# Reciprocal roots by Newton steps on VectorE, variances laid out by tiles, and the copy of the pairs' sums moved to VectorE in the causal attention

### What is the reference?

```python
def _layernorm(x, axis=-1, eps=1e-05):
    m = jnp.mean(x, axis=axis, keepdims=True)
    v = jnp.var(x, axis=axis, keepdims=True)
    return (x - m) / jnp.sqrt(v + eps)
...
x = x + _layernorm(_L0_attn_ref(_layernorm(x), ...))   # causal attention, 16 heads of 8
x = x + _layernorm(_L0_ffn_ref(_layernorm(x), ...))    # 16 experts, top 2
x = x + _layernorm(_L1_attn_ref(_layernorm(x), ...))   # attention without a mask
x = x + _layernorm(_L1_ffn_ref(_layernorm(x), ...))    # three blocks, as below
...
# one block of the last branch (three of them)
y = _qlora_linear(h, ...)
mu = jnp.mean(y, axis=-1, keepdims=True)
var = jnp.mean(jnp.square(y - mu), axis=-1, keepdims=True)
y = (y - mu) * jax.lax.rsqrt(var + EPS) * g + b
y = jax.nn.gelu(y, approximate=False)
h = _qlora_linear(y, ...) + h
```

### Which lines change?

The norms no longer take a root on ScalarE. VectorE finds 1/sqrt(v + eps) itself: a first guess by a shift and a subtraction on the bits, and three Newton steps of three dependent operations. In the three blocks the variances come out as 128 x 128 (row j*8 and on for tile j, by a sliding window of a matrix with eight columns of 1/128), the same steps run on that tile, and TensorE spreads it tile by tile. In the causal attention VectorE copies the sums of pair p-1 behind its second unit of maxima of pair p+2 for all but the last three pairs; its loop over the pairs is written out.

```diff
+ROOT_BITS = float(0x5F3759DF)
+ROOT_STEPS = 3
+TR = P // RT
...
+                s.by_dve = PAIRS - 3
...
-            def deviation(act, nm, it):
-
-                act.wait_ge(nm.var_ready.handle, nm.var_ready.at(it, 1))
-                act.activation(sd[:], var[:], ACT.Sqrt, bias=eps_col[:]).then_inc(nm.sd_ready.handle, 1)
...
-                        if kt == 1 and p:
+                        if kt == 1 and p and not (at.causal and p - 1 < at.by_dve):
                             take_sums(p - 1)
...
-                        if (p, kt) in norms:
-                            deviation(act, norms[p, kt], 0)
...
-            attention_exp(act, at1, {(PAIRS - 2, 3): pj1.norm, (PAIRS - 1, 3): nM})
+            attention_exp(act, at1)
...
-                    act.wait_ge(f_var.handle, f_var.at(it, k + 1))
-                    act.activation(sdc, bank[4], ACT.Sqrt, bias=eps_col[:]).then_inc(f_sd.handle, 1)
...
-                dve.scalar_tensor_tensor(var[:], mdif[:], 0.25, v1[:], ALU.mult, ALU.add).then_inc(nm.var_ready.handle, 1)
-                dve.wait_ge(nm.sd_ready.handle, nm.sd_ready.at(it, 1))
-                link(dve.reciprocal(rstd[:], sd[:]))
+                link(dve.scalar_tensor_tensor(var[:], mdif[:], 0.25, v1[:], ALU.mult, ALU.add))
                 linked()
+                link(dve.tensor_scalar(halved[:], var[:].bitcast(i32), 1, None, ALU.logical_shift_right))
+                link(dve.tensor_scalar(m2[:], var[:], -0.5, None, ALU.mult))
+                linked()
+                link(dve.tensor_scalar(rstd[:].bitcast(i32), halved[:], -1.0, ROOT_BITS, ALU.mult, ALU.add))
+                linked()
+                for _ in range(ROOT_STEPS):
+                    link(dve.tensor_tensor(v1[:], rstd[:], rstd[:], ALU.mult))
+                    linked()
+                    link(dve.tensor_tensor(v1[:], v1[:], m2[:], ALU.mult))
+                    linked()
+                    link(dve.scalar_tensor_tensor(rstd[:], v1[:], 1.5, rstd[:], ALU.add, ALU.mult))
+                    linked()
...
+            def reciprocal_root(dve, src, chain, it, before):
+                # eps added to the bank's 128 x 128, then the same eleven operations on fvar, fbits, fneg, fsqr, froot
...
+                def take_sums(p):
+
+                    if p < 0:
+                        return
+                    dve.wait_ge(at.pv_done.handle, at.pv_done.at(p, TB))
+                    s = at.ctx_stored[p % 2]
+                    dve.wait_ge(s.handle, s.at(p // 2, 0))
+                    dve.tensor_copy(cst[p % 2][:], pv).then_inc(at.ctx_evac.handle, 1)
...
+                        if at.causal and i == 1:
+                            take_sums(it * RING + u - 3)
...
-                with dve.Fori(0, PAIRS // RING - 1) as it:
+                for it in range(PAIRS // RING - 1):
...
-                    dve.wait_ge(f_sd.handle, f_sd.at(it, k + 1))
-                    for half in (slice(0, CW // 2), slice(CW // 2, CW)):
-                        dve.reciprocal(rsc[:, half], sdc[:, half]).then_inc(f_rs.handle, 1)
+                    dve.wait_ge(f_var.handle, f_var.at(it, k + 1))
+                    reciprocal_root(dve, bank[4][:, 0:P], f_root, it, k * ROOT_CHAIN)
...
-                    q = P // CH
                     for u in range(CH):
                         pe.wait_ge(f_sq.handle, ev(f_sq, k, u))
-                        last = pe.matmul(bank[4][u * q:(u + 1) * q, :], mean_mat[:, 0:q], sq[:, cols(u)], start=True, stop=True,
-                                         tile_position=(0, u * q))
+                        for j in range(4 * u, 4 * u + 4):
+                            last = pe.matmul(bank[4][:, 0:P], rows_of[:, P - (j + 1) * TR:2 * P - (j + 1) * TR], sq[:, tok(j)],
+                                             start=j == 0, stop=j == RT - 1)
                     last.then_inc(f_var.handle, 1)
-                    for h, half in enumerate((slice(0, CW // 2), slice(CW // 2, CW))):
-                        pe.wait_ge(f_rs.handle, f_rs.at(it, 2 * k + h + 1))
-                        for u in range(CH):
-
-                            last = pe.matmul(bank[u][:, half], ident[:, u * q:u * q + 1].to_broadcast([P, P]), rsc[:, half],
+                    pe.wait_ge(f_root.handle, f_root.at(it, (k + 1) * ROOT_CHAIN))
+                    for u in range(CH):
+                        for j in range(4 * u, 4 * u + 4):
+                            last = pe.matmul(bank[u][:, inchunk(j)], ident[:, j * TR:j * TR + 1].to_broadcast([P, P]), froot[:],
                                              start=True, stop=True)
-                            if h:
-                                last.then_inc(f_spread.handle, 1)
+                        last.then_inc(f_spread.handle, 1)
```

### What does the profiler show before the change?

How to read it: one execution, slowest core, us unless ns; L and a number is a source line. 1 busy time by engine, 2 the same in 40 slices (tenths; PEclk the granted TensorE clock), 3 DMA queues, 4 the chain that set the end, 5 groups by cost and what they waited for, 6 DMA issues and landing times. The chain is left out here.

```text
span 1764.9 us, 37023 instructions
## 1 busy us (share of the span) xinstructions
PE 1499.3 (85%) x14368; PEld 613.8 (35%) x14376; DVE 1345.6 (76%) x1941; ACT 1160.4 (66%) x2324; POOL 313.5 (18%) x672
## 2 busy tenths in 40 slices
PE   3479999999999798569955899999999999998655
PEld 2245555555554443334430222222222222313323
DVE  4758888888885445744477899999999999934766
ACT  4428888888886222432240899999999999865353
POOL 4402232222221000200020021121211212210000
PEclk9659999999997899769975899999999999957878
DMA  4331111111210100230004011110110111001000
GB/s 95 116 100 35 40 42 37 36 40 47 60 48 6 51 0 1 35 65 9 1 14 59 13 33 26 27 32 24 32 28 25 45 37 42 23 4 51 24 0 24
DMA packets 103315, 62.90 MB, mean 36 GB/s; under 512 B 73408, under 2 KB 79632, under 8 KB 103152
## 3 DMA queue, kind: packets, MB, share of 16 engines
q1 hardware_dynamic: 91760, 52.73, 11.8%
q0 software_dynamic: 9808, 6.66, 1.9%
q10 hardware_dynamic: 1584, 1.26, 0.3%
HBM read 39.84 MB, written 19.92 MB: 34 GB/s over the span
## 5 line engine op out<-in xcount | busy, mean ns | idle before, releaser
L928 DVE TENSOR_REDUCE negm<-wide 128x1 f32<-128x1024 f32 (+3 forms) x896 | 942.2, 1107 | 108.8 <-PE wide L1118 81.0
L686 ACT ACTIVATE Pr<-bank 128x512 f32<-128x512 f32 (+3 forms) x1792 | 895.0, 554 | 134.1 <-PE bank L1170 67.0
L1192 PE MATMUL bank<-Pr,Vop 128*32 128x256 f32 (+1 forms) x6912 | 561.9, 386 | 25.7 <-ACT cst L694 25.5
L1138 PE MATMUL wide<-Kop,Qop 48*128 48x512 bf16 (+3 forms) x1792 | 527.1, 373 | 46.6 <-DVE negm L928 39.3
L1170 PE MATMUL bank<-Qop,Kop 51*128 51x512 bf16 (+3 forms) x1984 | 548.4, 350 | 18.7 <-ACT Pr L686 11.6
L1170 PEld LDWEIGHTS bank<-Qop,Kop 51*128 51x128 bf16 x1984 | 139.3, 94 | 353.4 <-ACT Pr L686 273.0
L1192 PEld LDWEIGHTS bank<-Pr,Vop 128*32 128x32 f32 x6912 | 143.8, 109 | 271.2 <-issue 135.1
L571 POOL DMA_DIRECT2D ctxT<-cst x256 | 140.2, 560 | 188.3 <-ACT cst L694 186.8
L1138 PEld LDWEIGHTS wide<-Kop,Qop 48*128 48x128 bf16 x1792 | 118.8, 94 | 91.7 <-DVE negm L928 65.7
L541 POOL TENSOR_TENSOR mp<-negm,nought 128x16 bf16<-128x16 f32 x64 | 13.8, 215 | 722.5 <-DVE negm L928 722.5
L1118 PE MATMUL bank<-corner,corner_eye 64*128 64x64 bf16 x1024 | 110.2, 192 | 0.0
(11 more groups left out here) (214 smaller groups left out, 1413.6 us busy)
## 6 DMA issues: line engine op xcount, KB each, us to landing
ctxT<-cst POOLq DMA_DIRECT2D x256, 18.0 KB, 2.1
scr_0q<-parts SPq DMA_DIRECT2D x4, 768.0 KB, 3.9
scr_0k<-parts SPq DMA_DIRECT2D x4, 768.0 KB, 5.3
Qop<-scr_0q SPq DMA_DIRECT2D x64, 48.0 KB
Kop<-scr_0k SPq DMA_DIRECT2D x64, 48.0 KB
parts<-ctxT SPq DMA_DIRECT2D x12, 256.0 KB, 3.3
parts<-rden SPq DMA_DIRECT2D x12, 256.0 KB, 3.5
scr_1q<-parts SPq DMA_DIRECT2D x64, 48.0 KB, 2.2
```

What stands on the lines that cost most here:

```text
L686: act.activation(by_head(Pr[kt % 4])[:, a, c:c + n], at.bank[e][:, 0:n], ACT.Exp)\
L928: dve.tensor_reduce(negm[u % 2][:, heads[0]:heads[-1] + 1, qt], src, AX.X, ALU.max, negate=True)\
L1138: last = pe.matmul(w[:, 0:m], Qop[u][rows, tok(qt)], Kop[u][rows, c:c + m], start=True, stop=not diag)
L1192: last = pe.matmul(pv[32 * k:32 * k + 32, lo * P:hi * P], Vop[u][:, kt, a, :], by_head(Pr[kt % 4])[:, a, c:c + (hi - lo) * P], start=kt == ...
```

### How long did it take before?

| | before |
|---|---|
| median of the runs | 1766.75 us |
| profiled execution, time and span | 1766.75 us, 1764.9 us |
| TensorE matmuls, busy | 1499.3 us (85%) |
| VectorE busy | 1345.6 us (76%) |
| ScalarE busy | 1160.4 us (66%) |
| ScalarE table loads at the norms' roots | 10, 1283 ns each |
| table loads before the blocks' roots / before their GELUs | 5 / 6, 1283 ns each |
| table loads before exponentials | 6, 1283 ns each |
| copy of the sums on ScalarE | 64, 619 ns each |
| causal attention, 250 to 600 us: VectorE's maxima, busy and idle before them | 230.9 us, 48.8 us |
| the same stretch: ScalarE's exponentials, busy and idle before them | 238.8 us, 65.8 us |

### Did it help?

Slower: a run takes 2.7% more time than it did.

| | before | after |
|---|---|---|
| median | 1764.6 us (4 runs, 1761.09 to 1767.39) | 1811.97 us (4 runs, 1810.17 to 1813.89) |
| span of the profiled execution | 1764.9 us | 1808.4 us |
| TensorE matmuls, busy | 1499.3 us | 1500.1 us |
| VectorE busy | 1345.6 us | 1393.7 us |
| ScalarE busy | 1160.4 us | 1105.2 us |

The ratio is 1.027, with a 95% interval of 1.0251 to 1.0289. I had forecast 1781 us with a range up to 1796. ScalarE did get 55 us lighter and VectorE 48 us heavier; TensorE did no more work, but waited more.

A forecast was written before the change was run, and what follows sets the result against it. Outside the attentions one chain over all engines was taken to bound the kernel, inside the causal attention TensorE. Terms of +20, +11, -8 and -8 us were summed to +15 us: 1781 us, 80% range 1760 to 1796.

The forecast's parts named there:

- the sums: Causal attention, copy moved to VectorE: half of TensorE's 14 us wait for ScalarE's copy counted as gained, -8 us.
- The attentions' ends: Four roots with table loads leave ScalarE's row of exponentials, 2.9 us each, about three quarters counted: -8 us.
- The norms: Eleven dependent steps replace ScalarE's root and the reciprocal: 1.65 us more for each of 12 norms, +20 us.
- The blocks: From last square to spread, 4.7 us instead of 2.9: +1.8 us in each of six blocks, +11 us.
- The variance products: In each changed block, about 0.9 us of the last tiles' products pass behind the last square.
- The reciprocal: In each old block, its first half takes 0.88 us, half of 1.76, before the spread.
- The twelve dependent steps on 128 elements: In each changed block, the steps following the variances, estimated at 0.31 us each.
- The rival: ScalarE's queue holds TensorE at causal pairs' heads: 0.62 us off 29 pairs, -18 us; kernel about 1755 us; faster 0.20.
- The rival's other half: At the attentions' ends, the roots had also stood waiting for their variances: -25 us.

### Why was the prediction wrong?

The direction was right; the size was not: +15 us forecast, +47 measured.

**The main cause is where VectorE's copy of the pairs' sums stands.** Putting the copy back on ScalarE, and nothing else, took the kernel from 1811.97 to 1774.91 us; moving it alone in the kernel before cost 38.1 us; leaving it on VectorE, one reduction earlier, gave 1779.65 us. The copy waits behind a second reduction of 1024 elements that does not concern it. TensorE's standstill at each causal pair's head grew from 0.55 to 1.21 us, and the plain pair from 13.62 to 14.35 us. In ten of the 28 pairs between VectorE's copies TensorE's granted clock fell to half (1.2 GHz) right behind the standstill, and such a pair took 15.8 us.

The step of the prediction that failed is the one on the sums. I read that TensorE waited 0.47 us a pair for ScalarE's copy, said that VectorE's stands behind a reduction of 1.1 us and adds 0.7 us of work, and counted half of the wait as a gain: -8 us. The measured term is +37. (Its small sizes were off too: the 10.9 us lie in 20 pairs, 0.54 us each, and half of 14 is 7, so the terms add up to +16.) Three things were wrong in it:

- I had the numbers for the wait and did not lay them out in time. In the kernel before, the old pair's last weighing ends at 409.88 us. VectorE has begun two reductions of 1024 elements at 408.71 and is through with them at about 411.0; a copy of 0.68 us would end near 411.7, where ScalarE's ended at 411.00. That makes the standstill of 0.55 us about 1.2, an estimate from these rows. The changed kernel has 1.21. Done that way, the term is a loss before any run.
- I counted the wait for ScalarE's copy as a gain without asking what a copy holds up on VectorE. With the copy behind the first reduction TensorE waited for it 0.10 us instead of 0.47, but the next reduction, now behind the copy, freed TensorE's bank for the maxima 0.47 us later, and the pair took 13.70 us against 13.61. Neither place on VectorE gained anything.
- I left the clock out. It added 14.7 us to the 20.4 of the waits. The wait is 1.2 us in the ten long pairs and in the others alike, so its length alone doesn't decide, and the kernel with the copy moved alone has the same waits and lost the clock in ten pairs of which only two are the same. What picks them stays open.

**The attentions' ends.** I forecast -8 us, three quarters of four stops, for taking four roots, with table loads to and fro, out of ScalarE's exponentials. The stop itself was exact (2.91 us, with two table loads in it), but the term was mis-sized: -30.3 us with that part alone. It went by the stops and left out the clock: behind the first stop in the second attention, which left TensorE idle for 2.50 us, the clock was at half for the 48 us that followed. Without the roots it stayed at full speed there. ScalarE's regular waits of 0.89 us for TensorE in those pairs were to be seen in the profile before, and so was the clock of 0.50; I had not looked at that stretch. The Trainium skill, "ScalarE: Activation LUTs", section on what a table load costs, gives 1283 ns for the load and about 1380 ns more for a drain, 2.66 us for every switch to a different set. The load agrees (1283 ns), but between the load's end and the next activation lie 0.01 us here, so the trace's 2.91 us for a root with two switches stands and not twice 2.66.

**The norms.** +20 us forecast, +22.1 measured. This step was right: from the variance to the shift and scale it went from 0.84 us (1753.18 to 1754.02 in the chain before) to 2.59 (1794.92 to 1797.51 in the timeline after), in steps of 0.21 us. That is 1.75 us a norm, 21 us in twelve.

**The blocks.** +11 us forecast, +16.3 (two profiled executions) to +19.7 or +20.5 (medians) measured with the six new blocks taken out. Two terms were mis-sized, one of them hidden by the other:

- The variance products. I counted 0.9 us behind the last square, for four products of sixteen. In fact all sixteen follow the last layer's matmuls in TensorE's queue and take 3.58 us in a row, 2.9 us of it behind the last square. The old four were 32 columns wide and ran beside each other: four of 1.2 us each (two records of 0.6) in 1.90 us. The Trainium skill, "TensorE: Matmul & The Clock Gate", part 3 on packing small matmuls, says that products at different tile positions run concurrently in the array; the trace agrees, with 1.90 us against 3.58 for the same columns. Giving up the stripes gave up that concurrency.
- The reciprocal. I took the chain's 1.76 us for both halves; it was the first half alone (two took 3.37 us). The spread had started 3.84 us behind the last square, not 2.9, which is 0.9 us a block in the change's favour.

The twelve dependent steps on 128 elements took 3.91 us, 0.33 each; I had 0.31.

**The rival.** I had written that the kernel would end faster if ScalarE's queue held TensorE at the heads of the causal pairs, so that the copy's whole 0.62 us came off each. TensorE did wait there for ScalarE's copy, 0.54 us in the kernel before, but no time came off: with VectorE copying behind its first reduction another wait of nearly the same size took its place. Whether the pair would be shorter with neither is not shown. The rival's other half, that the roots at the ends had stood waiting for their variances, was wrong: each of the four began 0.01 us behind its table load. That its -25 us lies near the measured -30.3 is luck; the clock made the difference.

### What carries over to other kernels?

Before moving an instruction to another engine, write down when its input is ready, what stands ahead of it in the new queue, and when its reader needs it; the free share of the new engine says nothing on that. Here one reduction's difference in place, with the same work on every engine, was worth 32 us.

Where TensorE is the pace, read the granted clock beside each stretch before costing a stop: in this kernel a stop of 2.9 us let the clock fall and cost the time that followed at half speed too. And of this change only the part that takes table loads out from between the exponentials pays (-30.3 us); the norms outside the attentions and the blocks are better left with their root on ScalarE, whose table load a norm hides ahead of a wait (in the first round's last norm it was over 6 us before the variance came).

### What did the runs show of the hardware?

- A standstill of 1.2 us, in a stretch where TensorE is otherwise nearly always busy, was followed by half clock in 10 of 28 pairs, in both kernels that had it, 0.2 to 1.3 us behind its end; standstills of 0.55 us in the same places were not, in any of the 29 spacings of the kernel before. A fall cost 1.5 us.
- Once at half clock behind a stop, TensorE can stay there: in the second attention's end it was at 0.50 for 48 us behind a standstill of 2.50 us, although the profile has matmuls busy for 17.64 of 19 us in the first of these windows.
- A table load took 1283 ns each time, and where four roots stood between exponentials, root and next exponential began 0.01 to 0.02 us behind their loads.
